# The beginning of a four-layer kernel: the softmax scale in the row maximum's constant, the first weights split in quarters, statistics moved back

## The diff under test

The scale moves from the Q weights and Q bias into the constant of the row maximum, which multiplies the scores anyway; GpSimd's scalings go away. The first weights are loaded in four transfers of 512 columns, and ScalarE and VectorE split them in four steps. Q's and K's quarters come first, one on either side of the turning of batch 0; V's and O's quarters, and the statistics of batches 1 to 3 with their inverse roots, come after Q's and K's remainders. Identity, mask, biases and the output bias have semaphores of their own.

```diff
@@ plan()
     do("a_norm", 0)
-    for b in range(1, BATCH):
-        do("stats", b)
-    do("rstd", 4, NT)
+    do("a_w0", 0)
     for f in range(KT):
         do("a_turn", 0, f)
-    do("a_w0")
+    do("a_w0", 1)
     for which in range(2):
         do("a_proj", 0, which)
         after(1, "a_proj_lo", 0, which)
     flush()
+    do("a_w0", 2)
+    do("stats", 1)
+    do("a_w0", 3)
+    for b in range(2, BATCH):
+        do("stats", b)
+    do("rstd", 4, NT)
@@ loads
             load_x(0)
-            e.dma_start(ident_f[:, :], ident).then_inc(dma_const, 16)
+            e.dma_start(ident_f[:, :], ident).then_inc(dma_ident, 16)
+            for part in range(4):
+                cols = slice(512 * part, 512 * part + 512)
+                e.dma_start(raw[:, cols], wa[0][:, cols]).then_inc(dma_w0[part], 16)
+            e.dma_start(bias[:, :, :], ba).then_inc(dma_bias, 16)
             e.dma_start(mask[:, SEQ - P:SEQ], mask_tri).then_inc(dma_const, 16)
-            e.dma_start(raw[:, 0:GWORDS], wa[0]).then_inc(dma_w[0], 16)
-            e.dma_start(bias[:, :, :], ba).then_inc(dma_bias, 16)
@@ TensorE, a_proj and a_v
-                    q.wait_ge(*w_split.after(g, 3))
+                    q.wait_ge(*w_split.after(g, 3 if g else which))
...
-                    q.wait_ge(*w_split.after(g, 3))
+                    q.wait_ge(*w_split.after(g, 3 if g else 2))
@@ ScalarE, a_w0
-                    q.wait_ge(dma_w[0], 16)
-                    q.wait_ge(*scaled.after())
-                    copy(W_hi[:, 0, :], raw[:, 0:GWORDS]).then_inc(w_first_high.next(), 1)
-                    q.wait_ge(dma_bias, 32)
+                    (part,) = k
+                    cols = slice(512 * part, 512 * part + 512)
+                    q.wait_ge(dma_w0[part], 16)
+                    copy(W_hi[:, 0, cols], raw[:, cols]).then_inc(w_first_high.next(part), 1)
+                    if part == 1:
+                        q.wait_ge(dma_bias, 16)
@@ VectorE, a_w0
-                    q.wait_ge(dma_const, 32)
-                    q.wait_ge(*w_first_high.after())
-                    remainder(W_lo[:, 0, :], raw[:, 0:GWORDS], W_hi[:, 0, :]).then_inc(w_split.next(0, 3), 1)
-                    q.wait_ge(dma_bias, 32)
-                    q.wait_ge(*scaled.after())
+                    (part,) = k
+                    cols = slice(512 * part, 512 * part + 512)
+                    q.wait_ge(*w_first_high.after(part))
+                    remainder(W_lo[:, 0, cols], raw[:, cols], W_hi[:, 0, cols]).then_inc(w_split.next(0, part), 1)
+                    if part == 1:
+                        q.wait_ge(dma_const, 16)
+                        q.wait_ge(dma_bias, 16)
+                        q.wait_ge(*mask_zero.after())
@@ VectorE, row maximum
-                    e.tensor_tensor_reduce(s_ap, s_ap, mask[:, SEQ - cols:SEQ], -1.0, 3.0e38, ALU.add, ALU.min,
+                    e.tensor_tensor_reduce(s_ap, s_ap, mask[:, SEQ - cols:SEQ], (-SCALE_A, -1.0)[w], 3.0e38, ALU.add, ALU.min,
@@ GpSimd
-            e.memset(mask[:, 0:SEQ - P], 0.0)
-            e.wait_ge(dma_bias, 32)
-            e.wait_ge(dma_w[0], 16)
-            e.tensor_scalar(bias[:, 0, :], bias[:, 0, :], SCALE_A, None, ALU.mult)
-            e.tensor_scalar(raw[:, 0:512], raw[:, 0:512], SCALE_A, None, ALU.mult).then_inc(scaled.next(), 1)
+            e.memset(mask[:, 0:SEQ - P], 0.0).then_inc(mask_zero.next(), 1)
@@ GpSimd, a_wsplit
-                    if part == 0:
-                        e.tensor_scalar(raw[:, cols], raw[:, cols], SCALE_A, None, ALU.mult).then_inc(
-                            w_scaled.next(g, part), 1)
-                        q.wait_ge(*w_scaled.after(g, part))
```

More of the change, by code:

```diff
@@ L435, in hybrid_program @@
         dma_x = [sem(f"x_loaded{b}") for b in range(BATCH)]
-        dma_const = sem("masks_loaded")
+        dma_const = sem("mask_loaded")
+        dma_ident = sem("identity_loaded")
         dma_small = sem("mix_tables_loaded")
@@ L439, in hybrid_program @@
         dma_w = [sem(f"wa_loaded{g}") for g in range(NG)]
+        dma_w0 = [sem(f"wa_first_loaded{part}") for part in range(4)]
         dma_bias = sem("biases_loaded")
+        dma_bo = sem("bo_loaded")
         dma_bw = sem("b_weights_loaded")
@@ L450, in hybrid_program @@
             tally(n) for n in ("stats_summed", "stats_aggregated", "eps_added", "std_rooted", "rstd_inverted"))
[L451 to L454, removed]
+        xn_made, xn_turned, xt_high, xt_low = (
+            tally(n) for n in ("xn_made", "xn_turned", "xt_high", "xt_low"))
+        w_first_high, w_high, w_split, o_biased = (
+            tally(n) for n in ("wa_first_high", "wa_high", "wa_split", "x_biased"))
         first_norm = tally("b_first_normed")
+        mask_zero = tally("mask_zero")
+        mask_zero.expect()
         projected, qk_high, qk_low, v_made, v_high, v_low = (
@@ L531, in hybrid_program @@
             elif step == "a_w0":
-                scaled.expect()
-                w_first_high.expect()
-                w_split.expect(0, 3)
+                w_first_high.expect(*k)
+                w_split.expect(0, *k)
             elif step == "a_bias":
@@ L537, in hybrid_program @@
             elif step == "a_wsplit":
-                if k[1] == 0:
-                    w_scaled.expect(*k)
                 w_high.expect(*k)
@@ L769, in _ @@
             load_x(0)
-            e.dma_start(ident_f[:, :], ident).then_inc(dma_const, 16)
+            e.dma_start(ident_f[:, :], ident).then_inc(dma_ident, 16)
[3 more added lines that the diff above has]
+            e.dma_start(bias[:, :, :], ba).then_inc(dma_bias, 16)
             e.dma_start(mask[:, SEQ - P:SEQ], mask_tri).then_inc(dma_const, 16)
-            e.dma_start(raw[:, 0:GWORDS], wa[0]).then_inc(dma_w[0], 16)
-            e.dma_start(bias[:, :, :], ba).then_inc(dma_bias, 16)
             for b in range(1, BATCH):
                 load_x(b)
-            e.dma_start(bo_bc[:, :], bo.to_broadcast([P, DM])).then_inc(dma_bias, 16)
+            e.dma_start(bo_bc[:, :], bo.to_broadcast([P, DM])).then_inc(dma_bo, 16)
             for dst, src in ((wv_t_sb, wv_t), (router_sb, router), (conv_sb, conv_w)):
@@ L780, in _ @@
             for step, *k in STEPS:
-                if step == "a_w0":
+                if step == "a_w0" and k[0] == 3:
                     q.wait_ge(*w_split.after(0, 3))
@@ L851, in columns @@
                 return last
-            e.wait_ge(dma_const, 32)
+            e.wait_ge(dma_ident, 16)
             for step, *k in STEPS:
@@ L918, in _ @@
                     s = (u // BATCH) % 2
+                    q.wait_ge(*w_split.after(u // BATCH, 3))
                     kb = free_bank(step, u, half)
@@ L1731, in _ @@
                     q.wait_ge(*xt_low.after(b, 1))
+                    q.wait_ge(dma_bo, 16)
                     e.tensor_tensor(tiles, tiles, bo_bc[:, :].unsqueeze(1).to_broadcast([P, 4, DM]),
```

## What the kernel has to compute

```python
def attn_a(x, W_Q, W_K, W_V, W_O, b_Q, b_K, b_V, b_O):
    q = jnp.einsum('bpd,hde->bphe', x, W_Q) + b_Q
    k = jnp.einsum('bpd,hde->bphe', x, W_K) + b_K
    v = jnp.einsum('bpd,hde->bphe', x, W_V) + b_V
    scores = jnp.einsum('bqhe,bkhe->bhqk', q, k) / ATTN_SCALE      # sqrt(128)
    scores = jnp.where(causal, scores, IGNORE)
    attn = jax.nn.softmax(scores, axis=-1)
    z = jnp.einsum('bkhe,bhqk->bqhe', v, attn)
    return jnp.einsum('bqhe,hed->bqd', z, W_O) + b_O

x = x + attn_a(layernorm(x), ...)
x = x + ffn(layernorm(x), ...)
x = x + attn_b(layernorm(x), ...)
x = x + ffn(layernorm(x), ...)
```

## The kernel as it stood

| | us |
|---|---|
| median of 3 runs | 1402.52 |
| lowest to highest | 1400.65 to 1403.34 |
| the profiled execution's own time | 1402.86 |
| its span in the trace | 1401.0 |
| TensorE busy (PE) | 1249.5 (89%) |
| VectorE busy (DVE) | 1007.9 (72%) |
| ScalarE busy (ACT) | 883.7 (63%) |
| GpSimd busy (POOL) | 683.7 (49%) |

### One profiled run, no edit

One profiled execution on the slowest core, in us unless ns is written; L12 is line 12 of the kernel. 1 busy time (PEld: TensorE's weight loads), 2 busy tenths in 40 slices (PEclk: granted clock), 3 DMA queues, 4 the chain that ended last, 5 costly groups with the idle time before them and its releaser, 6 DMA issues.

```text
span 1401.0 us, 23499 instructions
## 1 busy us (share of the span) xinstructions
PE 1249.5 (89%) x8000; PEld 1082.1 (77%) x8000; DVE 1007.9 (72%) x2881; ACT 883.7 (63%) x2448; POOL 683.7 (49%) x713
## 2 busy tenths in 40 slices
PE   3899999999999999999966756999989999997784
PEld 3789999999999999999856755777667767775784
DVE  5676666666666666667738967778778878885696
ACT  3666666666666666666655415678768768776661
POOL 1734435253443525324437744466556556774453
PEclk9999999999999999999988968999999999999897
DMA  4000000000000000100021120000000000000001
GB/s 137 1 31 1 31 1 31 1 1 31 1 31 1 31 1 1 31 1 1 1 68 38 38 90 1 1 1 1 1 1 1 1 1 2 1 1 1 1 16 46
DMA packets 16199, 23.88 MB, mean 17 GB/s; under 512 B 5840, under 2 KB 13392, under 8 KB 15056
## 3 DMA queue, kind: packets, MB, share of 16 engines
q1 hardware_dynamic: 16080, 22.37, 5.0%
HBM read 20.27 MB, written 2.10 MB: 16 GB/s over the span
## 4 chain that ended last, share of the span: by engine, by line
PE 59%; DVE 21%; ACT 12%; POOL 3%; issue 3%; DMA 1%; POOLq 0%; SPq 0%; DVEq 0%; ACTq 0%
PE bank L830 15%; PE bank L831 15%; PE bank L832 15%; PE bank L841 6%; PE bank L1074 4%; ACT b_probs L1147 3%; DVE bank L1423 3%; DVE m_oo L1586 2%; DVE b_qr L1678 2%; DVE stats L1348 1%; DVE b_Ul L1360 1%; ACT b_Qh L1097 1%; DVE b_Ql L1360 1%; ACT b_PT L1097 1%; DVE OP_lo L1360 1%
## 5 line engine op out<-in xcount | busy, mean ns | idle before, releaser
L1759 POOL TENSOR_TENSOR a_probs<-a_probs,a_rinv 128x128 f32<-128x128 f32 (+3 forms) x256 | 184.3, 721 | 382.4 <-DVE a_rinv L1430 382.2
L1423 DVE CUSTOM_DVE_ANT_0 bank<-bank,mask 128x128 f32<-128x128 f32 (+3 forms) x512 | 249.3, 488 | 9.3 <-PE bank L832 7.5
L1147 ACT ACTIVATE a_probs<-bank,a_negmax 128x128 f32<-128x128 f32 (+3 forms) x256 | 135.1, 528 | 162.3 <-DVE a_negmax L1423 162.3
L1759 POOL TENSOR_TENSOR b_probs<-b_probs,b_rinv 128x256 f32<-128x256 f32 (+2 forms) x192 | 165.7, 870 | 133.4 <-DVE b_rinv L1430 127.0
L1147 ACT ACTIVATE b_probs<-bank,b_negmax 128x128 f32<-128x128 f32 (+3 forms) x256 | 134.7, 526 | 70.0 <-DVE b_negmax L1423 69.5
L841 PE MATMUL bank<-ident_f,b_probs 128*128 128x128 f32 x640 | 118.2, 283 | 20.0 <-ACT b_PT L1097 19.0
L1360 DVE TENSOR_TENSOR a_PTl<-bank,a_PTh 128x384 fp32r<-128x384 f32 (+2 forms) x256 | 115.9, 453 | 9.0 <-ACT a_PTh L1097 0.5
L1097 ACT ACTIVATE a_PTh<-bank 128x384 fp32r<-128x384 f32 (+2 forms) x256 | 105.1, 411 | 26.0 <-PE bank L841 25.5
L830 PE MATMUL bank<-OP_hi,a_W_hi 128*128 128x512 f32 x256 | 107.6, 420 | 13.6 <-DVE a_W_lo L1360 12.4
L1097 ACT ACTIVATE b_PT<-bank 128x128 f32<-128x128 f32 (+3 forms) x256 | 110.6, 433 | 12.0 <-PE bank L841 11.9
L841 PE MATMUL bank<-ident_f,a_probs 128*128 128x128 f32 x640 | 111.8, 273 | 5.8 <-DVE a_PTl L1360 5.8
(11 more groups left out here) (195 smaller groups left out, 4184.6 us busy)
## 6 DMA issues: line engine op xcount, KB each, us to landing
raw<-wa SPq DMA_DIRECT2D x8, 1024.0 KB, 4.8
X<-x SPq DMA_DIRECT2D x4, 512.0 KB, 7.8
b_wo<-wout_b SPq DMA_DIRECT2D x4, 512.0 KB, 4.4
out<-X SPq DMA_DIRECT2D x16, 128.0 KB, 1.8
b_qbt<-wqb_t SPq DMA_DIRECT2D x8, 128.0 KB, 2.5
b_wqraw<-wqb_pe SPq DMA_DIRECT2D x8, 128.0 KB, 4.4
raw<-wmix SPq DMA_DIRECT2D x2, 384.0 KB, 4.3
b_tabs<-rope_tab SPq DMA_DIRECT2D x1, 768.0 KB, 4.4
```

What stands on the lines that cost most here:

```text
L1147: e.activation(probs[:, n % 2, i, 0:cols], bank[kb][:, 0:cols], ACT.Exp, bias=negmax[:, n % 8, i:i + 1], scale=-1.0, accum_out=rowsum[:, n ...
L1423: e.tensor_tensor_reduce(s_ap, s_ap, mask[:, SEQ - cols:SEQ], -1.0, 3.0e38, ALU.add, ALU.min, (a_negmax, b_negmax)[w][:, n % 8, i:i + 1]). ...
L1759: e.tensor_tensor(pr, pr, (a_rinv, b_rinv)[w][:, n % 8, i:i + 1].to_broadcast([P, cols]), ALU.mult).then_inc(normed[w].next(n, i), 1)
```

## Measured

The edit hardly moved the run time (-0.22%).

| | before | after |
|---|---|---|
| median of 14 runs, us | 1402.51 | 1399.37 |
| lowest to highest | 1400.65 to 1403.87 | 1398.21 to 1400.12 |
| span of the profiled execution | 1401.0 | 1397.6 |

The ratio of the times is 0.9978, with a 95% interval from 0.997 to 0.9987: 3.1 us less, of which the interval allows 1.8 to 4.2 us.

A forecast was written before the change was run, and what follows sets the result against it. TensorE, busy throughout from 90 us, leaves gain only in the beginning, where VectorE's in-order work limits it: 2.7 us there plus 1 us from GpSimd make 3.7 us, so 1398.8 us, range 1396.5 to 1401.2.

The forecast's parts named there:

- an earlier beginning of VectorE: Beginning, to first row maximum: VectorE starts it 3.1 us earlier, less 0.4 us for the Exp table load: 2.7 us.
- a shorter list of GpSimd: First group, 45 to 53 us: GpSimd loses the scaling of 1.49 us per group, which counts in part: 1 us.
- The first projection 11 us earlier, of which VectorE lets only 3 through: Beginning: first projection at 11.7 us, 11 us earlier; VectorE's in-order work leaves the first maximum only 3.1 us earlier.
- A quarter's remainder at 0.9 us: First weights' split on VectorE: each quarter's remainder takes 0.9 us, two weight quarters 1.8 us.
- the expected 26.7 us: VectorE's first row maximum: starts at about 26.7 us, after two weight quarters, three batches of statistics and the inverse roots.
- The Exp table load taking back 0.4 us: Beginning, ScalarE: the Exp table load comes behind a late square root and takes back 0.4 us, leaving 2.7 us.
- TensorE's clock as the way to no gain: Idle about 21 to 28 us, TensorE runs next projections at half speed (2.6 us); with further dip, about 1403.5 us.
- the further dip late in the beginning: Part of the clock's way to no gain: another dip late in the beginning costs 2 us more.

## Afterwards

### Why the time was right and one term of its sum had the wrong sign

The forecast of 1398.8 us and the measured 1399.37 us lie close together. The forecast summed an earlier beginning of VectorE (2.7 us) and a shorter list of GpSimd (1 us). The first term was too small, the second had the wrong sign. That they add up to nearly the measured time is in part luck: VectorE's lead, by which its operations start earlier than in the kernel before, was 3.5 us instead of 2.7 us at the third unit, GpSimd's shorter list then cost 1.0 us of it instead of bringing 1 us, and 0.5 us came back in stretches with another granted clock, of which the sum had nothing.

**The cause.** The gain of 3.1 us comes from the split of the first weights in quarters. It takes V's and O's quarters out of the way of the first projection: VectorE and ScalarE no longer split all 2048 columns ahead of it. With the quarters alone in the kernel before, the time fell from 1401.9 to 1397.79 us, 4.1 us less; VectorE's lead there was 2.9 us at the third unit and 3.8 us from the sixth on, behind a stretch in which the granted clock was higher than before. The other part of the change, the scale moved out of GpSimd, costs time: alone it made the kernel 2.3 us slower (1404.2 against 1401.9 us, with an interval from 1.3 to 3.9 us), and with one GpSimd pass of 1.49 us per group put back in the changed kernel the time fell by 1.6 us, to 1397.81 us, though the intervals of the two ratios overlap a little. The two parts alone add up to 1.8 us of gain against the 3.1 us measured; each has an interval of more than 1 us either way, so the rest is not resolved. Set against the trace of the kernel before, the later layers alone, which the change and the experiments do not touch, came out between 1.2 us longer and 1.5 us shorter. So VectorE's lead inside layer A tells more than the difference of two times: it is 3.06 us at the ninth unit and 3.03 us at the last; from 90 to 400 us TensorE is busy throughout in both.

**The first projection 11 us earlier, of which VectorE lets only 3 through: right.** TensorE started it at 11.96 instead of 22.69 us, and VectorE's first row maximum came at 26.22 instead of 29.86 us. With the statistics put back in front, the first projection started at 19.47 us, and the kernel took 1399.3 us, the same as the changed one. With two batches of statistics moved into the 3.64 us in which VectorE waits for the projection, the first maximum came at 22.62 us and the kernel took 1396.14 us. So TensorE's lead was worth nothing, and VectorE's list set the beginning: the move of the statistics merely exchanged their place with a wait on the same engine.

**A quarter's remainder at 0.9 us: mis-sized.** It was taken as a fourth of the 3.58 us for 2048 columns. A quarter took 0.68 us. The 3.58 us held a collision: GpSimd's addition of the output bias began at 18.14 us and took 2.34 us, VectorE's remainder began at 19.05 us.

```profile
18.14 2.34 POOL L1732 TENSOR_TENSOR X<-X,a_bo 128x1024 f32<-128x1024 f32 x1 [2.51 <-DVE OP_lo L1360]
```

Where two quarters ran beside this addition they took 3.47 us, and 1.28 us where nothing ran on GpSimd. Hence the maximum at 26.22 us and not at the expected 26.7 us.

**The Exp table load taking back 0.4 us: right in size, without lasting effect.** The first exponential came 3.23 us earlier (27.24 instead of 30.47 us), the first maximum 3.64 us. The second row maximum was 3.55 us earlier again (30.07 instead of 33.62 us).

**GpSimd's shorter list worth 1 us: this step failed.** It rested on GpSimd being busy for 7.57 of 8 us in a stretch in which TensorE waited 2.6 us. GpSimd did get ahead by 5.2 us (its first unbroken run of four multiplications of probabilities began at 40.37 instead of 45.58 us), more than VectorE's 3.5 us. But the wait followed VectorE, and GpSimd's earlier operations on two tensors now fell fully into VectorE's normalisation of batch 2. That normalisation went from 2.30 to 3.26 us, VectorE's lead from 3.5 to 2.6 us, and TensorE's wait from 2.62 to 3.58 us. The same happened with the scale alone (3.26 us, wait of 3.59 us), and was undone by the pass put back (2.17 us, wait of 2.48 us). With two of GpSimd's splits moved behind VectorE's normalisations these took 2.08 and 2.09 us instead of 3.26 and 3.43 us, and the kernel 1395.12 us: the collision is what lengthens the normalisation, and it cost VectorE 1.0 us. What the scale alone cost beyond that goes with TensorE's clock: VectorE was 0.7 us late behind the normalisation and 1.8 us late behind the stretch from 53 to 61 us, in which the granted clock was 0.63 instead of 0.82. After the change the clock was 1.00 there behind a wait just as long, so that the longer wait lowers the clock is not shown.

The Trainium skill, page "SBUF — State Buffer", section "Who interferes with whom", states that VectorE and GpSimd contend for one shared pair of ports, an exclusive lock: beside a VectorE instruction in a two-port mode, whoever issues first has it for the whole instruction and the other is blocked. In which mode VectorE's operations ran is not shown here. The trace agrees where GpSimd reads two tensors, in that VectorE's operation lasts as long as GpSimd's: an operation of the normalisation took 1.45 us beside one of 1.28 us, and 1.12 us beside one of 1.09 us. It differs where GpSimd reads one tensor: beside a pass of 1.59 us VectorE's operations took 0.70, 0.40 and 0.69 us, slowed at most and not held.

**TensorE's clock as the way to no gain: the clock fell, the loss did not come.** TensorE was idle for 5.87 us up to 27.87 us, and the granted clock from 28.8 to 37 us was 0.67 on average, between its two levels of 1.2 and 2.4 GHz (1.00 before the change). The third unit's projection then started at 34.32 us, 0.7 us behind the remainder that it needs (33.61 us). VectorE's lead at that unit's Q remainder was 3.5 us (37.93 instead of 41.46 us), as at the first maximum. From 53 to 61 us the clock was better than before (1.00 instead of 0.82), from 61 to 75 us worse (0.88 instead of 1.00). The first of these stretches in the kernel before:

```profile
53.00:61.00 8.00, 8.00 (x44) 7.11 (x44) 4.59 (x12) 5.24 (x15) 4.62 (x4) 0.82 0.00 0
```

VectorE's lead grew back from 2.6 us to 3.5 us at the sixth unit (68.48 instead of 71.95 us), fell to 3.06 us by the ninth, and stayed there: the further dip late in the beginning, priced at 2 us, did come, and 0.4 us were lost behind it. The spans differ by 3.4 us. How much of the 0.9 us up and the 0.4 us down the clock made was not isolated.

### What to carry to other kernels

Ask which engine's list in order releases the next stage: an earlier start on another engine is worth only what that list lets through, and work is moved for nothing when it changes places with a wait on its own engine. The gain lies in taking work off that list ahead of the release, or in filling its gaps. Before a shorter list on GpSimd is booked as gain, look at what VectorE does at the time to which GpSimd's work moves, and test it by putting the pass back.

### What the runs showed of the hardware that was not expected

A VectorE operation on 128x256 values in SBUF, some 0.4 us alone, took 1.45 us beside a GpSimd operation on two tensors that had started at the same time (44.65 and 44.66 us), and 0.40 to 0.70 us beside one on a single tensor. GpSimd loses too where VectorE came first: its addition of the output bias took 2.75 us instead of 2.34 to 2.41 us with the quarters alone and with the statistics back in front, where a quarter's remainder had started 0.2 us ahead of it. VectorE operations that read scores or projections from PSUM showed no such stretching: Q's remainder took 0.73 to 0.75 us throughout layer A, with GpSimd at work or not.
